# Pseudo-inverse: TensorE's middle four iterations as a hardware loop with register waits

**Profiler page.** The page is one execution under the profiler, slowest core; times in us unless marked ns, Lnnn a source line. Parts: engine busy times, 40 slices in busy tenths (PEclk is TensorE's granted clock), DMA queues, the critical chain, the costliest instruction groups (busy, mean ns, idle before and its releaser), DMA issues. The chain is left out here.

```text
span 6088.6 us, 219912 instructions
## 1 busy us (share of the span) xinstructions
PE 5375.2 (88%) x90240; PEld 3269.6 (54%) x90240; DVE 2974.9 (49%) x7659; ACT 3178.0 (52%) x9222; POOL 1809.8 (30%) x2146
## 2 busy tenths in 40 slices
PE   5599999997899998789999997888888888888888
PEld 4499888896566665655444443333333333333333
DVE  8577666775777776458888886000000000000000
ACT  5455555564666665358888885333333333333333
POOL 2000000002877775249999996000000000000000
PEclk7799999999999999999999998999999999999999
DMA  8631111224777774338787774011112111111111
GB/s 367 273 108 60 57 56 56 84 84 171 238 231 223 222 233 124 88 106 232 230 229 229 228 226 137 27 45 47 45 48 57 46 45 45 46 45 46 45 50 41
DMA packets 857419, 756.51 MB, mean 124 GB/s; under 512 B 71024, under 2 KB 732528, under 8 KB 853360
## 3 DMA queue, kind: packets, MB, share of 16 engines
q1 hardware_dynamic: 840784, 640.78, 35.3%
q0 software_dynamic: 14208, 101.45, 4.1%
q10 hardware_dynamic: 1440, 0.33, 0.0%
HBM read 425.72 MB, written 308.45 MB: 121 GB/s over the span
## 5 line engine op out<-in xcount | busy, mean ns | idle before, releaser
L2563 ACT ACTIVATE f_y<-f_acc 128x16 f32<-128x16 f32 x4096 | 749.6, 183 | 1550.8 <-PE f_acc L2532 1550.8
L2532 PEld LDWEIGHTS f_acc<-f_y,f_vT 128*32 128x32 f32 x32768 | 646.9, 108 | 1493.0 <-ACT f_y L2563 1481.8
L2532 PE MATMUL f_acc<-f_y,f_vT 128*32 128x16 f32 x32768 | 1048.0, 193 | 297.0 <-issue 8.2
L2521 PE MATMUL f_junk<-f_idle 128*32 128x512 bf16 x12368 | 1228.0, 377 | 1.9 <-issue 1.8
L2479 DVE TENSOR_TENSOR f_sum<-f_turned,f_t 128x512 f32<-128x512 f32 x128 | 88.5, 692 | 1758.8 <-PE f_turned L2514 1758.7
L533 POOL DMA_DIRECT2D hidden<-l_h x48 | 36.1, 754 | 1199.9 <-DVE l_hsum L733 973.1
L2239 DVE TENSOR_REDUCE o_m<-o_bank_l 128x8 bf16<-128x512 f32 x512 | 327.2, 680 | 100.0 <-PE o_bank_l L2016 100.0
L2521 PEld LDWEIGHTS f_junk<-f_idle 128*32 128x32 bf16 x12368 | 368.6, 99 | 0.6 <-issue 0.6
L1170 ACT ACTIVATE a_p<-a_s 128x512 f32<-128x512 f32 x512 | 264.1, 603 | 149.2 <-PE a_s L1055 149.2
L656 ACT ACTIVATE l_gate<-l_pf,l_bf 128x256 f32<-128x256 f32 (+7 forms) x512 | 201.8, 445 | 239.8 <-PE l_pf L583 214.9
L2196 ACT ACTIVATE o_p<-o_bank_s 128x512 f32<-128x512 f32 x512 | 264.3, 603 | 85.9 <-PE o_bank_s L2039 85.9
(11 more groups left out here) (281 smaller groups left out, 11826.7 us busy)
## 6 DMA issues: line engine op xcount, KB each, us to landing
o_v<-vals SPq DMA_DIRECT2D x256, 272.0 KB, 3.4
a_hid<-hidden SPq DMA_DIRECT2D x112, 520.0 KB, 4.7
hidden<-l_h POOLq DMA_DIRECT2D x48, 1040.0 KB, 6.2
skew<-gn_skew POOLq DMA_DIRECT2D x8, 6144.0 KB, 22.1
l_x<-skew SPq DMA_DIRECT2D x46, 1024.0 KB, 5.2
vals<-a_v SPq DMA_DIRECT2D x128, 272.0 KB, 3.5
gn_x<-in_x SPq DMA_DIRECT2D x16, 2048.0 KB, 16.0
a_xin<-in_x SPq DMA_DIRECT2D x128, 256.0 KB, 4.5
```

Source lines behind the costliest of these rows:

```text
L2521: nc.tensor.matmul(junk[rows, :], idle[:, 0:QUAD], idle[:, :], start=True, stop=True)
L2532: mm = nc.tensor.matmul(acc[k % 2][rows, t, :], vT[:, rows], before, start=False, stop=True, skip_group_check=True)
L2563: nc.scalar.activation(y[q][:, u, :], acc[u // RC % 2][:, u % RC, :], ACT.Sigmoid).then_inc(s_y, 1)
```

**Timings so far.**

| what | before |
|---|---|
| time, median of 3 | 6104.14 us (6097.73 to 6107.55) |
| profiled execution, its own time | 6090.24 us |
| its span | 6088.6 us |
| the six iterations of the pseudo-inverse, PE | about 2498 to 2644 us of the span |
| in these 146 us: PE busy, DVE busy, ACT busy, POOL busy | 105.5, 78.1, 47.4, 37.8 us |
| granted PE clock in the six stretches of 23 to 25 us | 0.97, 0.93, 0.93, 0.87, 1.00, 1.00 of full speed |
| instruction queue q8 over the whole span | 715 packets, 11.71 MB |
| PE instructions over the whole span | 90240 matmuls and 90240 weight loads |

**Reference program.**

```python
def moore_penrose_pinv(x, iters=6):
    abs_x = jnp.abs(x)
    col = abs_x.sum(axis=-1).max()
    row = abs_x.sum(axis=-2).max()
    z = jnp.swapaxes(x, -1, -2) / (col * row)
    I = jnp.eye(x.shape[-1], dtype=x.dtype)
    for _ in range(iters):
        xz = x @ z
        z = 0.25 * z @ (13.0 * I - xz @ (15.0 * I - xz @ (7.0 * I - xz)))
    return z
```

**Change tried.** On PE alone, iterations 1 to 4 become the body of a loop that runs four times; iterations 0 and 5 stay written out. Inside the loop the values that waits compare with are computed from the loop's register. Ahead of each group of matmuls in the loop, after its waits, stands one increment of a new semaphore that nobody waits on (`gate`). The matmuls, their order and the other engines' streams are the same.

```diff
--- before.py
+++ after.py
@@ -1422,6 +1422,7 @@
         s_pz = sems.sem("i_pz")
         s_new = sems.sem("i_new")
         s_z = sems.sem("i_z")
+        s_gate = sems.sem("i_gate")
 
         block = ctx.enter_context(nc.Block())
 
@@ -1564,8 +1565,18 @@
                                               start=True, stop=True)
                 mt.then_inc(s_x, 1)
 
+            def opening(k):
+
+                return isinstance(k, int) and k == 0
+
+            def gate(k):
+
+                if not isinstance(k, int):
+                    pe.sem_inc(s_gate, 1)
+
             def product(k, c, left, sem):
 
+                gate(k)
                 for j in range(QCH):
                     n = QCH * c + j
                     for r, side in TILES:
@@ -1578,10 +1589,10 @@
                 pe.wait_ge(s_tb, NQC * k + c + 1)
                 if c in LATE:
                     pe.wait_ge(s_tq, 2 * NQC * k + 2 * (c - 2) + 2)
-                elif k:
+                elif opening(k):
+                    pe.wait_ge(s_xc, 2 * NQC + 2 * (c + 2) + 2)
+                else:
                     pe.wait_ge(s_tq, 2 * NQC * (k - 1) + 2 * (c + 2) + 2)
-                else:
-                    pe.wait_ge(s_xc, 2 * NQC + 2 * (c + 2) + 2)
                 product(k, c, lambda r, side, n: pz[HEAD[r], 0, side, n, :], s_q)
 
             def second(k, c):
@@ -1591,14 +1602,14 @@
                 product(k, c, lambda r, side, n: pz[HEAD[r], 0, side, n, :] if r == side else other[HEAD[r], n, :], s_q)
 
             def third(k, c):
-                low = 1 if k == PINV_ITERS - 1 else 0
+                low = 1 if isinstance(k, int) and k == PINV_ITERS - 1 else 0
                 pe.wait_ge(s_tq, 2 * NQC * k + 2 * c + 2)
-                if k == 0:
+                if opening(k):
                     pe.wait_ge(s_first, 2 * c + 2)
                 for part in range(2):
-                    count = 2 * NQC * k + 2 * c + part + 1
-                    if count > 2:
-                        pe.wait_ge(s_new, count - 2)
+                    if not (opening(k) and c == 0):
+                        pe.wait_ge(s_new, 2 * NQC * k + 2 * c + part - 1)
+                    gate(k)
                     for j in range(QCH // 2):
                         n = QCH * c + QCH // 2 * part + j
                         for r, side in TILES:
@@ -1606,10 +1617,10 @@
                                                   tq[HEAD[r], side, n, :], pz[HEAD[r], low:2, side, n, :], start=True, stop=True)
                     mt.then_inc(s_pz, 1)
 
-            for k in range(PINV_ITERS):
+            def iteration(k):
                 for c in EARLY:
                     first(k, c)
-                if k:
+                if not opening(k):
                     for c in LATE:
                         third(k - 1, c)
                 for c in EARLY:
@@ -1620,6 +1631,11 @@
                     third(k, c)
                 for c in LATE:
                     second(k, c)
+
+            iteration(0)
+            with pe.Fori(1, PINV_ITERS - 1) as k:
+                iteration(k)
+            iteration(PINV_ITERS - 1)
             for c in LATE:
                 third(PINV_ITERS - 1, c)
```

**Effect.** Run time stayed within half a per cent, down by 0.28%.

The changed kernel took 6082.48 us (median of 8 runs, 6076.87 to 6084.37), the kernel before on the same chips 6100.6 us (6092.44 to 6107.55). The ratio is 0.9972, with a 95% interval of 0.9963 to 0.9981: 18 us less, or 0.28%. The profiled execution has a span of 6075.3 us, 13.3 us less than the one before.

A forecast was written before the change was run, and what follows sets the result against it. PE's pseudo-inverse was taken to lie wholly on the path to the end. Work of 16 us, data waits of 2 and register work of 2 to 4 replace 24 us, saving 12 to 13 over four iterations: 6091 us, range 6080 to 6105.

The forecast's parts named there:

- PE stood 4.9 us in 25 us: Pseudo-inverse, matmul side: idle time without a releaser, up to 1.9 us about every 128 matmuls, read as running out of fetched instructions.
- a body of 1,536 instructions stays on the chip: PE's loop in the pseudo-inverse: code fetched once serves four iterations, as the LSTM's loop, about as long, shows no such gap.
- a saving of 3 us four times: Pseudo-inverse iterations in the loop: 20 to 22 us each in place of 24, 12 to 13 us saved in all.
- 16 us of work for an iteration: PE's products in one pseudo-inverse iteration: eight of 64 columns at 1.0 us and four of 128 at 1.9 us.
- data waits of about 2 us: PE in a pseudo-inverse iteration: data waits add 2 us today, and some more appear where a gap hid them.
- 2 to 4 us per iteration on register waits and increments: PE's sequencer in the loop: cost added by 32 register waits and 16 increments with their register arithmetic.
- a jump to code that is gone: PE's loop jump finds its target gone: three jumps plus register work give 6139 us at worst, likelier 6120; slower had chance 0.08.

**Why the prediction was right, and which terms were off.**

The main cause of the gain: passes 2 to 4 of the loop run from code that is still on the chip, so PE no longer stands at the end of each 256 fetched instructions, and no longer runs at a lower clock behind some of these gaps. Three numbers show it. The instruction queue moved 696 packets of 256 instructions in place of 715, where three passes of 1,536 instructions are 18, and none of them started during passes 2 to 4. Each of those passes took 19.69 us where the written-out iterations took 22.85 to 26.06 us, and the matmul side had no wait without a releaser in a pass. With a body of two iterations, 3,072 instructions and otherwise the same waits and increments, 717 packets were moved and the kernel took 6105.07 us, 12 us more than the kernel before on its chip (6092.85 us).

- The prediction said that PE stood 4.9 us in 25 us because it ran out of fetched instructions. Right: those gaps are gone in the passes that fetch nothing, and there in every variant that fetches. In the iterations of the kernel before, packets start at least 3.3 us apart, and 128 matmuls of 64 columns, which use one up, leave in 2.3 us.
- It said that a body of 1,536 instructions stays on the chip, from the LSTM's loop, which shows no such gap. Right; the trace of the kernel before has no packet at all between 701 and 1149 us, inside the LSTM, and 3,072 instructions do not stay. The Trainium skill, page "Runtime: NRT & Kernel Launch", section "Instruction fetch mechanics", gives PE's instruction memory as 128 KiB or 2048 instructions, refilled in blocks of 16 KiB; both sizes of body and the packets of 16.4 KB agree with that. The same section says that a taken branch whose target is not in the current two-page window forces a fetch, and that the cost of crossing a 16 KiB boundary is mostly hidden. The traces differ on both: the jump over 1,536 instructions, six pages, fetched nothing and stood 0.33 us the first time and for a data wait of 0.56 us after that, and fetching written-out code left gaps of up to 1.9 us.
- It counted a saving of 3 us four times, 12 to 13 us. This step was mis-sized in two ways that cancelled in part, and that is luck. The first pass still fetches and lost 2.7 us (27.65 us against 24.93), so there are three passes that gain and not four. Each gains more, 24.7 - 19.7 = 5.0 us against the mean of the written-out iterations.
- One part of the larger gain was not foreseen: PE's busy time, most of it by the clock. The prediction took 16 us of work for an iteration before and after the change; with gaps of 4.9 us and data waits of about 2 us that makes 23 us, where the iterations before took 24.7 us on average. In the kernel before, a gap of 1.86 us stood where the granted clock fell from 1.00 to 0.67 over 4 us, and PE was busy 18.3 to 20.1 us for the work of an iteration in three of four; in passes 2 to 4, at 1.00 throughout, it was 16.04 us. Of the 14.6 us that these three passes gained, 7.8 us are less busy time and 6.9 us less idle time.
- It put 2 to 4 us per iteration on register waits and increments. Mis-sized: a pass of 19.69 us is 16.04 us of work and 3.65 us in which PE waits for data, with nothing beside them. Where PE waited for DVE or ACT, it started 0.14 to 0.15 us after their instruction ended, in the loop as in the kernel before, and in one wait of each pass 0.26 us; so at these waits about 0.1 us of this work shows in a pass. The data waits are the term that grew, 3.65 us where the prediction had 2 us and "some". Four loops of one pass each, which have all the register waits and increments but no kept code, took 6092.70 us beside 6092.85. An increment is not free where nothing hides it: 128 of them in front of the stage cost 17.6 us, 0.14 us each, and the 64 alone in written-out code made the kernel 11 us slower.
- It named a jump to code that is gone as the way to a slower kernel, 6120 us, at 6.4 us a jump. The mechanism is real: in the loop whose body was two iterations the jump showed a gap of 5.20 us with the clock near half of full around it, and that kernel was 12.4 us slower than four loops of one pass, which have the same waits and increments and no jump (6105.07 against 6092.70 us). It did not apply to a body of one iteration.
- The time itself: forecast 6091 us, 13 us less, and measured 6082.48 us, 18 us less (interval 12 to 23 us) than the 6100.6 us that the kernel before took over eight runs. The two profiled executions differ by 13.3 us, and no trace shows the other 5 us. With 128 increments put into both kernels alike, the loop was again worth 17.4 us (6094.59 against 6111.96 us).

What stays open: why the 64 increments cost 11 us with constant waits and nothing that could be measured with register waits in single-pass loops; why the first pass of the loop is 2.7 us longer than the iteration that it replaces; and which gaps the clock falls behind and which not.

**What to carry to other kernels.**

Where an engine stands again and again without a releaser, count instructions between the gaps: here they came every 128 matmuls with their weight loads, 256 instructions. If the stretch repeats, a loop whose body stays on the chip removes the gaps and the clock drops behind them, from the second pass on; a body of 1,536 PE instructions did and one of 3,072 lost 12 us instead. Between these two sizes nothing was measured. The packets of the instruction queue say at once whether the code was kept. What such gaps cost is more than their idle time: count PE's busy time for the same matmuls too.

**What the runs showed of the hardware that I had not expected.**

- PE jumped back over 1,536 instructions with 0.33 us of unexplained gap the first time and none after that, and about six packets fewer moved per kept pass (715, 709 and 696 packets for zero, one and three kept passes).
- A semaphore increment in PE's stream took 0.14 us when PE had nothing else to do (17.6 us for 128).
- PE was busy 18.3 to 20.1 us for the work of an iteration with fetch gaps and a mean granted clock of 0.87 to 0.93, 16.99 us with such gaps at full clock, and 16.04 us without gaps.
- The kept passes repeat to a hundredth of a us, 19.69 us each, though DMA traffic in them went from 150 to 54 GB/s; the iterations that fetch spread from 22.85 to 26.06 us.
